# Mamba scan: decay exponents from one row-tiled product per chunk, the causal mask finished by GpSimd

### Which function is being tuned?

```python
dt = softplus(dt + dt_bias)
A = -exp(A_log)
def scan_fn(state, inp):
    dt_t, x_t, B_t, C_t = inp
    decay = exp(A[None, :] * dt_t)
    state = state * decay[:, :, None, None]
    state = state + (x_t * dt_t[:, :, None])[..., None] * B_t[:, None, None, :]
    y_t = einsum('bhpn,bn->bhp', state, C_t)
    return (state, y_t)
y = y + x_part * repeat(D, HEADDIM)
g = y * silu(z)
g = g * rsqrt(mean(g ** 2) + EPS) * norm_w
return einsum('bld,df->blf', g, out_proj_w)
```

### Which lines change?

The exponents no longer come from six passes (mask, `partS` against a selector, a selector against `partT`) but from one product per chunk with 64 rows of contraction: six rows of `r1` parts against ones, three rows of ones against `cum` parts, and 31 rows of a staircase that adds -1e30 for `t` below `s` rounded down to a multiple of 4. Chunks 0 and 1 lie on partitions 0 to 63, chunks 2 and 3 on 64 to 127, and their products are issued in turn on the two halves of the array's rows. What the staircase leaves of the mask, GpSimd sets to zero with an `affine_select` on `M` after the exponential. GpSimd's order becomes select, `tmpS`, select, `tmpS` per pair of bodies, and it fills the new operand tiles at the start. The mask product on VectorE moves to one per body, for body `b+1`, after `Sst`. The parts come by 8 small DMAs per four bodies in place of 6 per 16.

```diff
@@ -279,7 +276,9 @@
         if j >= 11 and j % 4 == 3:
             g = j // 4 - 2
             e.wait_ge(c.z0.part.sem, 6 * g + 6)
-            e.dma_start(c.part_h[g], c.parts[:, (g % 2) * 768:(g % 2 + 1) * 768]).then_inc(s["part%d" % (g % 2)], 16)
+            e.dma_start(c.part_h[g].rearrange("a p t -> p a t"),
+                        c.parts[:, (g % 2) * 768:(g % 2 + 1) * 768].rearrange("p (a t) -> p a t", a=2)
+                        ).then_inc(s["part%d" % (g % 2)], 16)
             e.wait_ge(c.z0.tab.sem, g + 1)
             e.dma_start(c.tab_h[g], c.tab0[:, (g % 2) * 384:(g % 2 + 1) * 384]).then_inc(s["tab%d" % (g % 2)], 16)
     for b in range(2):
@@ -520,8 +518,8 @@
     c.winm = al("winm", [128, 6 * DM], BF16)
     c.xnb = al("xnb", [128, NCH * 512], BF16)
     c.tab = al("tab", [128, 2 * 384], F32)
-    c.partT = al("partT", [96, 2 * 512], BF16)
-    c.partS = al("partS", [96, 2 * 512], BF16)
+    c.dl = al("dl", [128, 2 * 1024], BF16)
+    c.dr = al("dr", [128, 2 * 2048], BF16)
     c.Gm = al("Gm", [128, 2 * 512], BF16)
     c.BT = al("BT", [128, 2 * 512], BF16)
     c.gd = al("gd", [128, 512], F32)
@@ -636,17 +634,27 @@
     b = m % 2
     if m >= 2:
         e.wait_ge(c.a.tY.sem, 16 * (m - 1))
-        e.wait_ge(c.a.D.sem, 16 * (m - 1))
         e.wait_ge(c.a.tmp.sem, 16 * (m - 1))
         e.wait_ge(c.a.Xt.sem, 16 * (m - 1))
     e.dma_start(c.tab[:, b * 384:(b + 1) * 384], c.tab_h[m]).then_inc(c.s["at"], 16)
-    for side, tile in ((0, c.partT), (1, c.partS)):
-        for r in range(3):
-            src = bass.AP(c.part_h.tensor, m * 128 * 768 + (3 * side + r) * 128,
-                          [[768, 32], [32 * 768, 4], [1, 128]])
-            dst = tile[32 * r:32 * r + 32, b * 512:(b + 1) * 512].rearrange(
-                "p (q t) -> p q t", q=4)
-            e.dma_start(dst, src).then_inc(c.s["at"], 16)
+
+
+def sp_a_parts(c, e, g):
+
+    m, hg, b = g // 4, g % 4, g % 2
+    if g >= 2:
+        e.wait_ge(c.a.D.sem, 4 * g - 4)
+    half = 128 * 384
+    for q in range(4):
+        rt, at = q // 2, b * 8 + q % 2 * 4
+        src = bass.AP(c.part_h.tensor, (2 * m + 1) * half + (q * 32 + 8 * hg) * 384,
+                      [[128, 6], [768, 4], [1, 128]])
+        e.dma_start(c.dl[64 * rt:64 * rt + 6, at * 128:(at + 4) * 128].rearrange(
+            "p (k t) -> p k t", k=4), src).then_inc(c.s["ad%d" % b], 16)
+        src = bass.AP(c.part_h.tensor, 2 * m * half + (q * 32 + 8 * hg) * 384,
+                      [[128, 3], [384, 8], [1, 128]])
+        e.dma_start(c.dr[64 * rt + 6:64 * rt + 9, at * 256:(at + 4) * 256].rearrange(
+            "p (h t) -> p h t", h=8), src).then_inc(c.s["ad%d" % b], 16)
 
 
 def sp_a_xn(c, e, m):
@@ -679,11 +687,16 @@
         sp_a_weights0(c, e, i)
     sp_a_xn(c, e, 0)
     sp_a_tables(c, e, 0)
+    e.wait_ge(c.a.zero.sem, 4)
+    sp_a_parts(c, e, 0)
+    sp_a_parts(c, e, 1)
     for m in range(-1, NMEGA):
         if 1 <= m + 1 < NMEGA:
             sp_a_tables(c, e, m + 1)
         for c2 in range(16):
             n = 16 * m + c2 + 16
+            if m >= 0 and c2 % 4 == 0 and 4 * m + c2 // 4 + 1 in range(2, 4 * NMEGA):
+                sp_a_parts(c, e, 4 * m + c2 // 4 + 1)
             if n < NB and (m < 0 or c2 >= 2):
                 sp_a_weights(c, e, n)
             if m == 0 and c2 < 8:
@@ -704,30 +717,71 @@
         e.wait_ge(s["as%d" % b], 16 * 16)
 
 
+def pool_a_select(c, e, n, zero):
+
+    e.wait_ge(c.a.E.sem, n + 1)
+    M = v3(c.M[:, (n % 3) * 1024:(n % 3 + 1) * 1024], 8)
+    c.a.mk.up(e.affine_select(M, M, pattern=[[0, 8], [1, 128]], compare_op=ALU.is_ge, fill=zero, base=0,
+                              channel_multiplier=-1))
+
+
+def pool_a_tmp(c, e, i):
+
+    m, hg, q = i // 16, i // 4 % 4, i % 4
+    if i % 16 == 0:
+        e.wait_ge(c.s["at"], 16 * (m + 1))
+    if i >= 1:
+        e.wait_ge(c.a.S.sem, i)
+    c.a.tmp.up(e.tensor_mul(
+        v3(c.tmpS[:, (i % 2) * 512:(i % 2 + 1) * 512], 8, 64),
+        v3(c.Sst[:, hg * 512:(hg + 1) * 512], 8, 64),
+        colrep(c.tab, (m % 2) * 384 + 256 + q * 32 + hg * 8, 8)))
+
+
 def pool_a(c, e):
 
     s = c.s
     c.a.zero.up(e.memset(c.Sst, 0.0))
     c.a.zero.up(e.memset(c.Sstb, 0.0))
+    c.a.zero.up(e.memset(c.dl, 0.0))
+    c.a.zero.up(e.memset(c.dr, 0.0))
+    e.wait_ge(c.a.zero.sem, 4)
+    ones, low, neg = c.c_ones, c.c_mask01, c.c_maskb
+    for rt in range(2):
+        p0 = 64 * rt
+        e.dma_start(c.dl[p0 + 6:p0 + 9, :].rearrange("p (k t) -> p k t", t=128),
+                    bass.AP(ones.tensor, ones.offset, [[128, 3], [0, 16], [1, 128]])).then_inc(s["ac"], 16)
+        for hh in range(2):
+            e.dma_start(c.dr[p0 + 3 * hh:p0 + 3 * hh + 3, :].rearrange(
+                "p (k h t) -> p k h t", h=2, t=128)[:, :, hh, :],
+                bass.AP(ones.tensor, ones.offset, [[128, 3], [0, 16], [1, 128]])).then_inc(s["ac"], 16)
+        e.dma_start(c.dl[p0 + 32:p0 + 63, 0:128],
+                    bass.AP(low.tensor, low.offset + 4 * 128, [[4 * 128, 31], [1, 128]])).then_inc(s["am"], 16)
+        e.dma_start(c.dr[p0 + 32:p0 + 63, 0:128],
+                    bass.AP(neg.tensor, neg.offset + 4 * 128, [[4 * 128, 31], [1, 128]])).then_inc(s["am"], 16)
+    e.wait_ge(s["am"], 4 * 16)
+    for rt in range(2):
+        p0 = 64 * rt
+        for tile, n in ((c.dl, 16), (c.dr, 32)):
+            first = tile[p0 + 32:p0 + 64, 0:128]
+            c.a.zero.up(e.tensor_copy(v3(tile[p0 + 32:p0 + 64, 128:n * 128], n - 1), rep_mid(first, n - 1)))
     later = [("wffn", c.wkb_h[j], c.wk_l[j]) for j in range(8)]
     for sem, dst, src in (("wffn", c.wrb_h, c.wr_l), ("wffn", c.wfb_h, c.wf_l), ("wqkv", c.wpb_h, c.wproj_l),
                           ("wqkv", c.wvb_h, c.wv_l)):
         later += [(sem, dst[h][:, k:k + DM], src[h][:, k:k + DM]) for h in range(2) for k in range(0, 4096, DM)]
     later += [("wqkv", c.wqkb_h[j], c.wqk_l[j]) for j in range(16)]
-    e.wait_ge(c.a.zero.sem, 2)
-    for i in range(NB):
-        m, hg, q = i // 16, i // 4 % 4, i % 4
-        if i % 16 == 0:
-            e.wait_ge(s["at"], 112 * (m + 1))
-        if i >= 1:
-            e.wait_ge(c.a.S.sem, i)
-        if i >= 8 and i % 2 == 0 and (i - 8) // 2 < len(later):
-            sem, dst, src = later[(i - 8) // 2]
-            e.dma_start(dst, src).then_inc(s[sem], 16)
-        c.a.tmp.up(e.tensor_mul(
-            v3(c.tmpS[:, (i % 2) * 512:(i % 2 + 1) * 512], 8, 64),
-            v3(c.Sst[:, hg * 512:(hg + 1) * 512], 8, 64),
-            colrep(c.tab, (m % 2) * 384 + 256 + q * 32 + hg * 8, 8)))
+    e.wait_ge(c.a.zero.sem, 8)
+    zero = e.to_reg(0.0)
+    for b in range(-16, NB, 2):
+        for j in range(2):
+            if 0 <= b + 2 + j < NB:
+                pool_a_select(c, e, b + 2 + j, zero)
+            i = b + 6 + j
+            if 0 <= i < NB:
+                if i >= 8 and i % 2 == 0 and (i - 8) // 2 < len(later):
+                    sem, dst, src = later[(i - 8) // 2]
+                    e.dma_start(dst, src).then_inc(s[sem], 16)
+                pool_a_tmp(c, e, i)
     e.wait_ge(s["wffn"], 16 * 24)
     e.wait_ge(s["wqkv"], 16 * 32)
 
@@ -796,28 +850,20 @@
 
 def pe_a_D(c, e, n):
 
-
-    m, c2 = n // 16, n % 16
-    bb = (m % 2) * 512
-    e.wait_ge(c.s["at"], 112 * (m + 1))
+    c2, g = n % 16, n // 4
+    if n == 0:
+        e.wait_ge(c.s["ac"], 6 * 16)
+        e.wait_ge(c.a.zero.sem, 8)
+    if n % 4 == 0:
+        e.wait_ge(c.s["ad%d" % (g % 2)], 128 * (g // 2 + 1))
     if n >= 1:
         e.wait_ge(c.a.E.sem, n)
-    two = bass.AP(c.sel.tensor, c.sel.offset + 2 * c2, [list(c.sel.ap[0]), [1, 2], [0, 128]])
-    for i in range(2):
-        bank = c.pb["CD"][:, i * 512:(i + 1) * 512]
-        e.matmul(v3(bank, 4), c.idb, rep_mid(c.maskb, 4), start=True, stop=False,
-                 skip_group_check=True)
-        for j in range(2):
-            q = 2 * i + j
-            e.matmul(bank[:, j * 256:(j + 1) * 256], c.partS[:, bb + q * 128:bb + (q + 1) * 128],
-                     two, start=False, stop=False, skip_group_check=True)
-        for hh in range(2):
-            out = bass.AP(bank.tensor, bank.offset + hh * 128,
-                          [list(bank.ap[0]), [256, 2], [1, 128]])
-            ins = e.matmul(out, fbc(c.sel[:, 2 * c2 + hh:2 * c2 + hh + 1]),
-                           c.partT[:, bb + i * 256:bb + (i + 1) * 256].rearrange(
-                               "p (q t) -> p q t", q=2),
-                           start=False, stop=(hh == 1), skip_group_check=True)
+    for q in (0, 2, 1, 3):
+        rt, at = q // 2, (g % 2) * 8 + (q % 2) * 4 + c2 % 4
+        ins = e.matmul(c.pb["CD"][:, q * 256:(q + 1) * 256],
+                       c.dl[64 * rt:64 * rt + 64, at * 128:(at + 1) * 128],
+                       c.dr[64 * rt:64 * rt + 64, at * 256:(at + 1) * 256],
+                       start=True, stop=True, tile_position=(64 * rt, 0))
     c.a.D.up(ins)
 
 
@@ -1057,7 +1103,7 @@
 
 def dve_a_M(c, e, n):
     m = n // 16
-    e.wait_ge(c.a.E.sem, n + 1)
```

(27 more changed lines are left out.)

### What did one profiled run look like?

The page is one execution under the profiler, slowest core; times in us unless marked ns, Lnnn a source line. Parts: engine busy times, 40 slices in busy tenths (PEclk is TensorE's granted clock), DMA queues, the critical chain, the costliest instruction groups (busy, mean ns, idle before and its releaser), DMA issues.

```text
span 3981.4 us, 72079 instructions; the slowest of 8 cores (3961.7 to 3981.4 us)
## 1 busy us (share of the span) xinstructions
PE 3382.6 (85%) x21034; PEld 1465.4 (37%) x21034; DVE 2426.5 (61%) x3777; ACT 2161.3 (54%) x2743; POOL 532.6 (13%) x888
## 2 busy tenths in 40 slices
PE   3367989989989976767788989999999999999987
PEld 2223444444444542322233333333333333333333
DVE  5578686686776844666766666554555554534554
ACT  3346575575665721012243646668677677778831
POOL 0001121111111111022121211111110111000010
PEclk9589999999999998989999999999999999999989
DMA  5486334343433315545555555544544544554444
GB/s 141 149 279 195 106 91 122 112 103 105 113 108 105 81 46 168 182 153 162 172 175 175 176 185 147 191 137 164 180 169 172 187 153 166 186 186 148 169 160 169
DMA packets 214895, 606.08 MB, mean 152 GB/s; under 512 B 32128, under 2 KB 55808, under 8 KB 199552
## 3 DMA queue, kind: packets, MB, share of 16 engines
q1 hardware_dynamic: 167408, 441.67, 33.6%
q0 software_dynamic: 28688, 84.31, 7.5%
q10 hardware_dynamic: 18432, 75.51, 6.1%
HBM read 514.24 MB, written 119.01 MB: 159 GB/s over the span
## 4 chain that ended last, share of the span: by engine, by line
PE 39%; DVE 9%; issue 6%; DMA 4%; ACT 3%; DVEq 0%; POOL 0%; ACTq 0%; SPq 0%; POOLq 0%
PE pA L1757 6%; PE pT L1687 5%; PE pB L1763 5%; PE pT L1683 4%; PE pT L1670 4%; PE pEF L1732 4%; PE pT L1693 3%; PE pT L1700 3%; PE pCD L1732 2%; PE pT L1677 2%; DVE den L2016 1%; DVE xrF L1964 1%; ACT pt L1848 1%; DVE t L1929 1%; DVE ogF L1989 1%
## 5 line engine op out<-in xcount | busy, mean ns | idle before, releaser
L1848 ACT ACTIVATE pt<-pEF,ebias 128x1024 bf16<-128x1024 f32 x576 | 615.2, 1068 | 656.5 <-PE pEF L1732 510.1
L1848 ACT ACTIVATE pt<-pCD,ebias 128x1024 bf16<-128x1024 f32 (+1 forms) x576 | 584.5, 1015 | 0.0
L1757 PE MATMUL pA<-pt,vb 128*64 128x512 bf16 (+3 forms) x2304 | 434.6, 375 | 30.3 <-POOL pt L1581 24.3
L1763 PE MATMUL pB<-pt,ones 128*64 128x512 bf16 (+3 forms) x2304 | 418.2, 364 | 0.0
L1042 DVE SCALAR_TENSOR_TENSOR acc<-xs,convw_sb,acc 128x512 f32<-128x512 bf16 x384 | 326.4, 850 | 38.0 <-ACT acc L955 7.3
L1683 PE MATMUL pT<-xkF,wsm 128*128 128x512 bf16 x1024 | 266.6, 404 | 62.9 <-DVE xrF L1964 32.6
L761 PE MATMUL pB<-xnb,winm 128*128 128x512 bf16 x1088 | 261.5, 384 | 46.4 <-ACT sz L1004 38.7
L1670 PE MATMUL pT<-xn,wsm 128*128 128x512 bf16 x1024 | 261.3, 384 | 40.7 <-DVE t L1929 34.5
L761 PE MATMUL pA<-xnb,winm 128*128 128x512 bf16 x1088 | 265.7, 388 | 30.2 <-DMA xnb<-xn_h 19.6
L1693 PE MATMUL pT<-wbg,kactF 128*128 128x512 bf16 x1024 | 253.1, 385 | 42.5 <-DVE ogF L1989 32.3
L1687 PE MATMUL pT<-wbg,xrF 128*128 128x512 bf16 x1024 | 250.8, 382 | 19.0 <-ACT xn2F L1800 14.2
(11 more groups left out here) (184 smaller groups left out, 5750.3 us busy)
## 6 DMA issues: line engine op xcount, KB each, us to landing
winm<-winb_h SPq DMA_DIRECT2D x238, 256.0 KB, 2.8
xa<-x SPq DMA_DIRECT2D x96, 512.0 KB, 7.8
xb<-x SPq DMA_DIRECT2D x96, 512.0 KB, 8.2
wsm<-wkb_h SPq DMA_DIRECT2D x128, 256.0 KB, 6.8
wbg<-wrb_h SPq DMA_DIRECT2D x32, 1024.0 KB, 6.7
wbg<-wfb_h SPq DMA_DIRECT2D x32, 1024.0 KB, 5.4
x<-xb POOLq DMA_DIRECT2D x64, 512.0 KB, 3.2
wsm<-wqkb_h SPq DMA_DIRECT2D x128, 256.0 KB, 2.9
```

Of the source, the lines that this page charges most:

```text
L1757: e.matmul(c.pb["A"][64 * half:64 * half + 64, off:512], c.vb[:, slot + kt * 128 + 64 * half:slot + kt * 128 + 64 * half + 64], c.pt[:, pt ...
L1763: ins = e.matmul(c.pb["B"][64 * half:64 * half + 64, off:512], c.ones64, c.pt[:, pt + half * 512:pt + half * 512 + 512 - off], start=(kt = ...
L1848: c.f.exp.up(e.activation(out, banks, AF.Exp, bias=c.ebias[:, 1:2], scale=0.125))
```

### What were the times without the change?

| what | value |
|---|---|
| median of 3 runs | 3991.17 us (3985.0 to 4234.69) |
| the profiled execution, its span | 3982.96 us, 3981.4 us on the slowest core |
| whole span: PE, DVE, ACT, POOL busy | 3382.6, 2426.5, 2161.3, 532.6 us |
| scan with exponents: first and last exponential start | 301.6 and 1472.0 us |
| window 440 to 1160 us (720 us): PE, DVE, ACT, POOL busy | 649.59, 514.73, 423.67, 103.56 us, clock 0.99 |
| one pair of bodies, 861.64 to 876.29 us (14.65 us): the same | 12.86, 12.64, 11.14, 2.66 us, clock 1.00 |
| one output phase, 1383.84 to 1416.43 us (32.59 us): the same | 31.37, 12.15, 4.30, 1.04 us, clock 1.00 |
| one exponent product (`pe_a_D`), from its first matmul (811.88 us) to the next unit's first (813.22 us) | 1.34 us |

### What was expected?

TensorE and VectorE were taken to share the limit. VectorE's returned gap and the select's cost nearly cancel, +11 to +22 us over 112 bodies, with perhaps 3 for fills: 3991 + 14 is 4005 us, range 3925 to 4090.

### Did it help?

The edit cost 2.0% of the run time.

The changed kernel takes 1.0199 times the kernel before, with a 95% interval of 1.0155 to 1.0243. It took 4066.29 and 4068.85 us, the kernel before beside it 3985.0 and 3991.17 us, and 3976 to 3998 us in the later rounds. The forecast was 4005 us with a range up to 4090 us and a chance of 0.69 on a difference within 2%. The time is in the range, but the change is a loss of about 80 us that is clear of the noise; whether it is more than 2% the interval leaves open.

A forecast was written before the change was run, and what follows sets the result against it.

The forecast's parts named there:

- TensorE's saving: Exponent product on TensorE: from about 1.3 us a body to 0.2 to 0.4, saving 0.9 to 1.1 us per body.
- The select's own time: GpSimd's new select on 1024 elements: estimated at 1.2 to 1.6 us, from 0.407 us on 256 elements.
- The step that failed: VectorE's 1.25 us gap before the mask product, waiting for the exponential, can close: about 0.7 us per body.
- The select's cost to VectorE: One select per body, two thirds beside taps, mask product or Xt, costs VectorE 0.75 to 0.9 us per body.
- The forecast's own factors: For VectorE's loss: select of 1.2 to 1.6 us, two thirds beside its work, 0.83 of GpSimd's time lost.
- The fills at the start: GpSimd's fills at the start of the scan may add 3 us.
- The last 16 bodies: End of the scan, where TensorE waits for the exponential: change of about 0.
- The rival to the slow side: Every select falls wholly on VectorE's taps, no gap absorbing it: 0.7 us net per body, about 4085 us; no separate chance.
- The other rival: Select that doesn't slow VectorE at all: 0.7 us less per body, 3912 us; no separate chance.

### Why was the prediction right about TensorE and wrong about VectorE?

**The main cause.** GpSimd's selects cost 118 us: the changed kernel takes 4066 to 4069 us, and without them 3948 to 3950. They cost it in two ways. One is where they stand in GpSimd's queue. The select waits for the exponential, the tmpS product waits behind it and then runs during VectorE's convolution taps, which it slows; with a memset in the select's place the kernel took 4005 to 4011 us, and with tmpS ahead of the memset 3952 to 3957. The other is that the select itself reads SBUF while the taps run: with the memset replaced by the true select, tmpS still behind it, the time goes from about 4010 to 4067 us. In this order of the steps they are 60 and 57 us; with tmpS put ahead of the true select the order counts for 73 us, and what the select still costs is about 44 (3988 to 3997 us for seven of eight executions, against 3950), so the split depends on the order and the sum does not. Against the 118 us stand 35 to 39 that the rest of the change gains, so the balance is a loss of about 80.

**TensorE's saving: right.** The forecast put the new exponent product at 0.2 to 0.4 us, about 1 us less per body. In the timeline four matmuls start at 900.61 us and the next work at 900.94, that is 0.33 us, where the old product kept TensorE for 1.34. Without selects this was worth 55 to 68 us (4005 and 4018 us with the old product, 3950 with the new). With selects it was worth nothing (4060 us with the old product, 4067 with the new), which fits a VectorE that then set the pace.

**The select's own time: a little too high.** Forecast 1.2 to 1.6 us, measured 1.09 with no VectorE work in its way, 1.12 on average between 440 and 1160 us.

**The step that failed: "VectorE, with one product per body and a body more of slack, can close its gap, about 0.7 us per body".** The gap in front of the mask product did close (35.6 us in a window of 720 before, 0.0 after). It opened again in front of the taps (20.0 us before, 65.6 after, over 68 bodies), which wait for ScalarE's `acc`, and ScalarE still loads its table and takes the exponential first. The wait for the exponential had been moved, not removed. In a pair of bodies VectorE's idle time rose by 0.36 us, 0.18 per body, where 0.7 was to be returned. So a pair grew by 1.87 us, 0.93 per body, in place of 0.1 to 0.2. Over all 112 bodies with projections the traces give 0.79 us each, 88 us, where the forecast had 11 to 22. That the gap outlives the selects is shown by the kernel without them: 71.5 us in front of the taps in the same window, and the same 2.37 us of idle VectorE in a pair. All that the change gains apart from the selects is 35 to 39 us, where closing the gap alone was to return 78.

**The select's cost to VectorE: too small, and hidden by a number that matches by luck.** The forecast let one select per body, two thirds of it beside VectorE's work, cost 0.75 to 0.9 us per body. VectorE's busy time rose by nearly that (12.64 to 14.15 us in a pair with the same 20 instructions, 0.76 per body), but as the difference of two changes that the forecast did not have. Three taps rose by 1.12 us (852 to 1224 ns each), and the mask product fell by 0.37 (1058 to 684 ns), since tmpS no longer started just ahead of it. The selects' part is the difference to the kernel without them: 2.41 us of busy VectorE in a pair, 1.2 per body, and in time 118 us, 1.05 per body. The forecast's own factors (1.2 to 1.6 us, two thirds, 0.83) give 0.66 to 0.89, so its lower end did not follow from them.

**What was overlooked.** A queue keeps its order. The forecast had no term for tmpS. It did not see that an instruction waiting for the exponential (6.24 us, at 900 us of the changed kernel) now stands ahead of tmpS, and that tmpS, which in even bodies had run beside the mask product, now falls on the taps. In the kernel without selects it lies in VectorE's gap. That order alone is worth 73 us in the changed kernel.

**The small terms.** The fills at the start were put at 3 us; the first exponential came 9.0 us later. The last 16 bodies were put at 0; they gained 11 us (60.7 to 49.3).

**The rival to the slow side** (every select falls wholly on the taps, no gap left to absorb it, 0.7 us per body, about 4085 us) was the nearer one in kind: no gap was returned, and of the two selects of a pair one fell wholly on the taps, with tmpS before it. Its sum does not come out: 0.7 us in 112 bodies on 3991 us, with 3 for the fills, is 4072 us, closer still to the measured 4067 than the 4085 it gave. The other rival, 3912 us for a select that doesn't slow VectorE, had the same wrong gap in it: even with no select at all the time was 3950 us.

**TensorE's clock is not the main cause.** Between 440 and 1160 us the granted clock fell from 0.99 to 0.93 of full speed, with TensorE busy for 584 us in place of 650. With the old product and the selects it stayed at 0.99 and the time at 4059 to 4061 us. With the new product, the true select and tmpS ahead of it the clock was 0.94, hardly higher, and 73 of the 80 us were gone. What the lower clock costs by itself was not isolated.

### What carries over to other kernels?

Before work goes to GpSimd, look at what VectorE does at that moment. Where VectorE's operation has two SBUF inputs, GpSimd's work that reads SBUF lengthens it, by 0.6 to 1.2 times that work's own duration in these traces, so a select that looks free by GpSimd's busy share (17% of the whole span here) can be paid for in full. In an in-order queue put the short, early-ready operation first and the one that waits for a late producer behind it; here that exchange alone was worth 73 of the 80 us. And when a gap is to be closed by moving its instruction, ask what the next one in line waits for: if it is the same producer, the gap moves too.

### What did the hardware show beyond what was expected?

- Reading, not being busy, is what counts against two-input operations. Three taps took 2.46 us beside a memset of 0.95 us and 3.10 beside a select at the same place; beside tmpS alone they took 3.24 us, beside tmpS and a memset 3.25, and beside tmpS and a select 3.88. The Trainium skill, page "SBUF — State Buffer", section "Who interferes with whom", says that a VectorE instruction with two SBUF inputs contends with a GpSimd instruction that reads SBUF and not with one that only writes it; this case's traces agree, and they show it for SCALAR_TENSOR_TENSOR (a tap took 1224 ns on average with selects, 866 without).
- Two operations of GpSimd can cost VectorE more than their own time: with tmpS (1.06 us) and a select (1.09 us) wholly inside them, the taps grew by 2.40 us (2.45 to 4.85). It depends on where they fall: a select alone, 0.95 us into the taps, took 1.61 us itself and lengthened them by 0.64.
- A memset does slow another kind of VectorE work. At the start of the scan 15 `dskip` scalings took 5.13 us before, and 9.58 after, beside GpSimd's fills of the new operand tiles. It was 5.13 in every kernel here without these fills and 9.58 to 9.59 in every one with them; a single scaling took 0.24 us at the median of the kernel before, and up to 3.59 in the changed one, whose longest fill takes 3.63. The same section of the skill names `tensor_scalar` among the operations that can take the shared pair in a two-port mode, against any GpSimd operation; the rows agree that such an operation can be held up by a memset, and no run here shows by which mode.

The two rows of `dskip`, of the kernel before and of the changed one:

```profile
200.35 5.13 DVE L1071 TENSOR_SCALAR dskip<-idb,drep_sb 128x128 bf16<-128x128 bf16 x15
```

```profile
199.76 9.58 DVE L1117 TENSOR_SCALAR dskip<-idb,drep_sb 128x128 bf16<-128x128 bf16 x15
204.96 3.63 POOL L747 MEMSET dr<- 128x4096 bf16 x1
```

- Why the mask product's new place costs the kernel with the old exponent product 20 to 30 us (from about 3984 to 4005 and 4018) was not settled; its trace shows a new wait of VectorE's `Xt` for ScalarE's `U`, 29.5 us in the window from 440 to 1160 us, where the kernel before had 0.2.
